# A mixture-of-experts block on one core: the first group through all experts unsorted, sorted chunks of two groups, layer norms on ScalarE, b2 as masked rows

## The diff under test

Group 0 is no longer sorted. For each expert (n) and each half of the group (i) it has four new steps: `firstup`, `firstrelu`, `firstdown`, `firstadd`; they use the banks MU and MD and the buffers `xT`, `hid` and `ysb` of the sorted tiles, so the first duo waits for the last of them. Three chunks of two groups remain, 69 tiles in 36 duos. The normalisations 1 and 3 become ScalarE activations with scale rstd and bias -mean*rstd, for which GpSimd makes two more small products; h2 is turned unscaled, and its scale and shift are applied as `h2T` is evicted. The bias b2 is one product of all tiles at a bank's start, with rows masked by expert, where each tile had one. `sgn` and one pass over the decays go. `ORDER` is new throughout; in it, the first steps `firstup` stand where group 2's levels begin, and the sorted tiles' first `tr.0` stands in group 6's levels, where before it stood in group 3's.

```diff
-CHUNKS = [[0], [1, 2], [3, 4], [5, 6]]
+CHUNKS = [[1, 2], [3, 4], [5, 6]]
...
+                elif step == "firstup":
...
+                    for j in range(HH):
+                        last = mm(MU[:, j * T:(j + 1) * T], w_own[:, n, j * P:(j + 1) * P], xT[:, i])
...
+                elif step == "firstdown":
...
+                    mm(MD[:, 0:T].rearrange("p (k d) -> p k d", k=TB), all_ones[0:PARTS],
+                       own_b2[:, n:n + 1].to_broadcast([PARTS, TB, D]), stop=False)
+                    pe.wait_ge(first_hid_ready, duo + 1)
+                    for k in range(TB):
+                        for j in range(HH):
+                            last = mm(MD[:, k * D:(k + 1) * D], hid[:, i, k, j], w_own[:, n, (HH + j) * P:(HH + j + 1) * P],
+                                      start=False, stop=k == TB - 1 and j == HH - 1)
...
                 elif step == "down":
...
+                    mm(MD[:, 0:size(n) * P], all_ones[0:PARTS], b2_rows.rearrange("p k d -> p (k d)"), stop=False)
...
-                        last = mm(o, rows.to_broadcast([PARTS, P]), b2_parts[:], start=False)
...
                 elif step == "alldown":
...
+                    mm((L0, L1)[p][:].rearrange("p (c d) -> p c d", c=NT), all_ones[0:PARTS],
+                       own_b2[:, n:n + 1].to_broadcast([PARTS, NT, D]), stop=False)
...
-                        last = mm(o, own_pick[:, n:n + 1].to_broadcast([PARTS, P]), b2_parts[:], start=False)
...
+                elif step == "firstadd":
...
+                        if n == 0:
+                            last = dve.tensor_scalar(sum_of, o, token_weight, None, ALU.mult)
+                        else:
+                            last = dve.scalar_tensor_tensor(sum_of, o, token_weight, sum_of, ALU.mult, ALU.add)
...
+                if step == "norm1":
+                    act.wait_ge(offset_ready[0], n + 1)
+                    wait(act, xn_ps, n)
+                    for t in range(NT):
+                        last = act.activation(xn[:, t], x_sb[:, n % XS, t], ACT.Identity, scale=rstd[:, 0, t:t + 1],
+                                              bias=offset[:, 0, t:t + 1])
```

More of the change, by code:

```diff
@@ L29 @@
[L29 to L82, removed]
-carry.7.2 wload.28 level.7.3 xT.27 level.7.4 carry.7.3 tr.28 store.23 copy.7.1 load.29 level.7.5 scatter.6.0 load.30
@@ L99 @@
-evict.40 store.40 up.42 allrelu.0 outstore.4 down.41 relu.42 tr.43 allup.1 xT.43 evict.41 store.41 up.43 allrelu.1
-down.42 relu.43 alldown.0 evict.42 store.42 down.43 allup.2 evict.43 store.43 logits.7 allrelu.2 alldown.1 choose.7
-gather.5.0 score.7 allup.3 weights.0 gather.5.1 add.0 allrelu.3 add.1 alldown.2 gather.5.2 allup.4 add.2 gather.5.3
-alldown.3 allrelu.4 gather.6.0 allup.5 add.3 gather.6.1 part.5 alldown.4 allrelu.5 both.5 gather.6.2 final.5 allup.6
-gather.6.3 add.4 outstore.5 alldown.5 allrelu.6 allup.7 add.5 part.6 alldown.6 allrelu.7 both.6 final.6 alldown.7
@@ L104 @@
-add.6 outstore.6 add.7 allfinal.0 outstore.7
+stats1.0 rstd.0.0 norm1.0 turn1.0 hT.0 keys.0 queries.0 kf.0 qsig.0 vg.0.0 qraw.0 vgc.0.0 decays.0 level0.0 vg.0.1
+copy0.0 level.0.2 vgc.0.1 stats1.1 level.0.3 carry.0.2 rstd.1.0 carry.0.3 level.0.4 copy.0.1 level.0.5 carry.0.4
+carry.0.5 level.0.6 copy.0.2 norm1.1 level.0.7 carry.0.6 carry.0.7 level.0.8 copy.0.3 level.0.9 carry.0.8 turn1.1
+carry.0.9 level.0.10 copy.0.4 hT.1 level.0.11 carry.0.10 carry.0.11 level.0.12 copy.0.5 keys.1 carry.0.12 level.0.13
@@ new lines @@
+carry.2.8 carry.2.9 vg.3.0 qsig.3 stats3.1 level.2.10 vgc.3.0 level.2.11 copy.2.4 rstd.1.2 firstup.0.1 carry.2.10
+carry.2.11 copy.2.5 level.2.12 firstrelu.0.1 qraw.3 level.2.13 carry.2.12 firstdown.0.1 copy6.2 carry.2.13 norm2.1
+decays.3 level.2.14 level.2.15 vg.3.1 copy7.2 carry.2.14 turn3.1 carry.2.15 vgc.3.1 firstup.1 h2.1 h2T.1 cross.2
+firstrelu.1 stats1.4 logits.1 ct.2 firstup.1.1 choose.1 rstd.4.0 level0.3 firstrelu.1.1 level.3.2 firstadd.0.1 score.1
+rank.1 copy0.3 norm1.4 mix.2 place.1 carry.3.2 level.3.3 og.2 level.3.4 stats2.2 turn1.4 turn2.2 hT.4 firstdown.1
@@ new lines @@
+cross.3 choose.2 rstd.5.0 ct.3 level0.4 firstadd.1.1 level.4.2 score.2 rank.2 copy0.4 norm1.5 level.4.3 carry.4.2
+place.2 firstdown.2 carry.4.3 copy.4.1 mix.3 firstrelu.3 table.0 level.4.4 level.4.5 turn1.5 firstup.3.1 hT.5 og.3
+scatter.1.0 numbers.0 stats2.3 turn2.3 keys.5 onT.3 carry.4.4 queries.5 carry.4.5 rstd.3.1 kf.5 copy.4.2 level.4.6
+firstadd.2 qsig.5 level.4.7 wog.3 carry.4.6 vg.5.0 carry.4.7 scatter.1.1 copy.4.3 out.3 vgc.5.0 qraw.5 decays.5
+level.4.8 level.4.9 scatter.1.2 firstdown.2.1 x2.3 vg.5.1 firstrelu.3.1 stats3.3 xload.7 scatter.1.3 vgc.5.1 firstup.4
@@ new lines @@
+firstrelu.6.1 level.5.15 firstdown.6 copy7.5 h2T.4 carry.5.15 firstup.7 decays.6 cross.5 firstrelu.7 logits.4
+firstadd.6 ct.5 stats1.7 firstup.7.1 firstdown.6.1 choose.4 rstd.7.0 level0.6 firstrelu.7.1 level.6.2 firstadd.6.1
+score.4 rank.4 copy0.6 firstdown.7 carry.6.2 place.4 table.1 level.6.3 mix.5 level.6.4 vg.6.0 og.5 scatter.3.0
+numbers.1 firstadd.7 turn2.5 vgc.6.0 stats2.5 tr.0 firstdown.7.1 onT.5 xT.0 scatter.3.1 carry.6.3 vg.6.1 copy.6.1
+level.6.5 vgc.6.1 carry.6.4 up.0 firstadd.7.1 norm1.7 scatter.3.2 carry.6.5 load.4 level.6.6 copy.6.2 tr.1 relu.0
@@ new lines @@
+level.6.7 load.5 carry.6.6 turn1.7 firstfinal.0 xT.1 level.6.8 rstd.5.1 hT.7 down.0 carry.6.7 outstore.0 copy.6.3 up.1
+scatter.3.3 evict.0 wload.4 carry.6.8 b2rows.1 level.6.9 relu.1 store.0 level.6.10 tr.2 keys.7 wog.5 xT.2 load.6
+carry.6.9 scatter.4.0 up.2 copy.6.4 kf.7 carry.6.10 out.5 relu.2 level.6.11 scatter.4.1 x2.5 level.6.12 tr.3 down.1
+stats3.5 xT.3 load.7 up.3 scatter.4.2 evict.1 wload.5 carry.6.11 copy.6.5 tr.4 relu.3 level.6.13 carry.6.12 store.1
+down.2 load.8 carry.6.13 copy6.6 rstd.5.2 xT.4 level.6.14 wload.6 level.6.15 evict.2 carry.6.14 up.4 copy7.6
@@ new lines @@
+carry.6.15 store.2 cross.6 relu.4 scatter.4.3 tr.5 down.3 load.9 norm2.5 queries.7 wload.7 ct.6 h2.5 turn3.5 xT.5
+evict.3 vg.7.0 h2T.5 store.3 up.5 qsig.7 vgc.7.0 qraw.7 logits.5 relu.5 decays.7 tr.6 down.4 xT.6 load.10 choose.5
+up.6 evict.4 wload.8 tr.7 relu.6 down.5 store.4 load.11 score.5 rank.5 wload.9 xT.7 level0.7 evict.5 place.5 store.5
+up.7 copy0.7 mix.6 relu.7 tr.8 og.6 down.6 xT.8 load.12 stats2.6 turn2.6 evict.6 wload.10 up.8 onT.6 rstd.6.1 store.6
+tr.9 relu.8 down.7 load.13 wog.6 xT.9 level.7.2 wload.11 evict.7 level.7.3 carry.7.2 out.6 carry.7.3 store.7 copy.7.1
@@ new lines @@
+up.9 x2.6 tr.10 relu.9 down.8 load.14 stats3.6 xT.10 level.7.4 evict.8 level.7.5 carry.7.4 store.8 rstd.6.2 up.10
+carry.7.5 copy.7.2 tr.11 relu.10 down.9 load.15 xT.11 level.7.6 norm2.6 level.7.7 carry.7.6 up.11 carry.7.7 evict.9
+copy.7.3 turn3.6 h2.6 store.9 relu.11 tr.12 down.10 load.16 h2T.6 level.7.8 xT.12 logits.6 evict.10 carry.7.8 store.10
+up.12 choose.6 tr.13 relu.12 down.11 load.17 xT.13 rank.6 evict.11 up.13 score.6 place.6 store.11 table.2 tr.14
+relu.13 down.12 load.18 xT.14 level.7.9 wload.16 evict.12 level.7.10 gather.1.0 carry.7.9 up.14 store.12 copy.7.4
@@ new lines @@
+numbers.2 carry.7.10 tr.15 relu.14 b2rows.2 down.13 scatter.5.0 xT.15 level.7.11 evict.13 level.7.12 up.15 carry.7.11
+copy.7.5 carry.7.12 tr.16 scatter.5.1 relu.15 down.14 xT.16 level.7.13 wload.17 evict.14 level.7.14 carry.7.13 copy6.7
+up.16 scatter.5.2 carry.7.14 wload.18 tr.17 relu.16 down.15 store.13 load.19 xT.17 store.14 level.7.15 scatter.5.3
+vg.7.1 wload.19 copy7.7 carry.7.15 tr.18 vgc.7.1 up.17 load.20 load.21 evict.15 load.22 scatter.6.0 xT.18 cross.7
+relu.17 store.15 down.16 ct.7 tr.19 evict.16 wload.20 up.18 xT.19 scatter.6.1 down.17 store.16 relu.18 load.23 tr.20
@@ new lines @@
+evict.17 wload.21 mix.7 xT.20 scatter.6.2 store.17 up.19 og.7 stats2.7 down.18 scatter.6.3 relu.19 tr.21 evict.18
+wload.22 turn2.7 xT.21 up.20 onT.7 store.18 gather.1.1 down.19 relu.20 tr.22 evict.19 wload.23 up.21 xT.22 gather.1.2
+load.24 down.20 relu.21 store.19 load.25 tr.23 load.26 evict.20 gather.1.3 up.22 xT.23 load.27 store.20 down.21
+relu.22 gather.2.0 tr.24 evict.21 up.23 load.28 xT.24 store.21 down.22 relu.23 gather.2.1 tr.25 part.1 up.24 load.29
+evict.22 rstd.7.1 both.1 relu.24 store.22 down.23 final.1 xT.25 gather.2.2 evict.23 up.25 store.23 outstore.1 tr.26
@@ new lines @@
+relu.25 down.24 load.30 wog.7 xT.26 wload.28 gather.2.3 evict.24 out.7 store.24 up.26 x2.7 gather.3.0 tr.27 relu.26
+down.25 stats3.7 load.31 xT.27 wload.29 evict.25 up.27 rstd.7.2 store.25 part.2 tr.28 down.26 load.32 relu.27 both.2
+gather.3.1 wload.30 xT.28 final.2 evict.26 up.28 norm2.7 store.26 gather.3.2 tr.29 down.27 outstore.2 relu.28 load.33
+turn3.7 xT.29 wload.31 evict.27 up.29 gather.3.3 h2T.7 store.27 tr.30 relu.29 down.28 load.34 gather.4.0 xT.30 allup.0
+wload.32 evict.28 store.28 up.30 gather.4.1 allrelu.0 tr.31 down.29 relu.30 load.35 gather.4.2 logits.7 xT.31 wload.33
@@ new lines @@
+evict.29 part.3 up.31 choose.7 store.29 tr.32 gather.4.3 relu.31 down.30 both.3 xT.32 allup.1 wload.34 evict.30
```

(119 more changed lines are left out.)

224 lines of the change are left out of this document (124 added, 100 removed).

## What the kernel has to compute

```python
h = layernorm(x) * (1 + ca) + sa                       # sa, ca, ga, sb, cb, gb from silu(c) @ wmod, per sequence
q, k, v = silu(h @ wq), sigmoid(h @ wk), h @ wv;  f = 1 - k
theta = cumsum(sign(f - 0.5)) * pi                     # q, k times cos, sin of theta
S = S * f + k v^T;  o = q S * scale                    # a gated scan along the tokens
x = x + ga * ((layernorm(o * sigmoid(h @ wg1 @ wg2)) * norm_w) @ wo)
h = layernorm(x) * (1 + cb) + sb
probs = softmax(h @ Wg);  the two best of 8 experts, scores normalised to sum 1
y_e = relu(h @ W1[e] + b1[e]) @ W2[e] + b2[e]          # 128 -> 256 -> 128
out = x + gb * sum_e score_e * y_e
```

## Baseline

| | before |
|---|---|
| median of three runs (lowest to highest) | 352.91 us (351.89 to 357.09) |
| profiled execution: time, span | 352.05 us, 350.3 us |
| mean granted TensorE clock | 0.921 of full |
| PE, PEld, DVE, ACT, POOL busy | 312.5, 257.8, 218.3, 149.1, 154.0 us |
| PE in 40 slices, tenths busy | 4677888878899999989899999995999999999994 |
| PEclk in 40 slices, tenths | 9995989668579999989999999999599999999999 |

### One profiled run, no edit

How to read it: one execution, slowest core, us unless ns; L and a number is a source line. 1 busy time by engine, 2 the same in 40 slices (tenths; PEclk the granted TensorE clock), 3 DMA queues, 4 the chain that set the end, 5 groups by cost and what they waited for, 6 DMA issues and landing times. The chain is left out here.

```text
span 350.3 us, 6890 instructions
## 1 busy us (share of the span) xinstructions
PE 312.5 (89%) x2039; PEld 257.8 (74%) x2039; DVE 218.3 (62%) x912; ACT 149.1 (43%) x438; POOL 154.0 (44%) x199
## 2 busy tenths in 40 slices
PE   4677888878899999989899999995999999999994
PEld 2355766765698898888799887894788887676662
DVE  2595889789769988958889835623005554214444
ACT  1223213113235554525644655751376666822340
POOL 4510121374021167727358823477771785017710
PEclk9995989668579999989999999999599999999999
DMA  7299501004003334232362963366776899302202
GB/s 209 95 409 364 221 0 31 7 33 116 0 15 122 99 107 122 69 90 69 114 196 90 274 174 102 97 203 187 251 197 181 236 277 265 103 24 53 75 24 60
DMA packets 47860, 46.97 MB, mean 134 GB/s; under 512 B 5096, under 2 KB 37712, under 8 KB 47312
## 3 DMA queue, kind: packets, MB, share of 16 engines
q1 hardware_dynamic: 44096, 38.80, 35.8%
q0 software_dynamic: 3584, 7.35, 6.9%
q10 hardware_dynamic: 144, 0.39, 0.4%
HBM read 32.07 MB, written 14.45 MB: 133 GB/s over the span
## 5 line engine op out<-in xcount | busy, mean ns | idle before, releaser
L465 POOL DMA_INDIRECT back<-rows_out,row_idx x56 | 54.4, 971 | 48.4 <-issue 34.6
L882 PE MATMUL L<-qk 128*128 128x64 f32 (+3 forms) x420 | 59.3, 281 | 6.1 <-DVE qk L693 4.8
L455 POOL DMA_INDIRECT rows_in<-h,row_idx x56 | 55.4, 989 | 20.7 <-issue 15.5
L882 PEld LDWEIGHTS L<-qk 128*128 128x128 f32 (+2 forms) x420 | 53.8, 196 | 12.5 <-DVE qk L693 7.3
L693 DVE TENSOR_TENSOR qk<-qk,decay 128x256 f32<-128x256 f32 x96 | 39.6, 437 | 36.1 <-PE L L882 35.8
L431 POOL TENSOR_TENSOR var_eps<-mean_var,eps 128x4 f32<-128x4 f32 x24 | 5.9, 248 | 108.0 <-DVE mean_var L638 107.8
L882 PE MATMUL MD<-wbuf,hid 128*128 128x128 f32 x208 | 36.3, 300 | 2.0 <-ACT ysb L547 2.0
L541 ACT ACTIVATE hid<-MU,wbuf 128x128 f32<-128x128 f32 x104 | 29.9, 369 | 19.0 <-PE MU L882 19.0
L882 PE MATMUL MU<-xT,wbuf 128*128 128x128 f32 x208 | 29.9, 287 | 3.2 <-issue 2.7
L882 PEld LDWEIGHTS MD<-wbuf,hid 128*128 128x128 f32 x208 | 28.9, 201 | 4.1 <-issue 2.3
L882 PEld LDWEIGHTS MU<-xT,wbuf 128*128 128x128 f32 x208 | 26.8, 198 | 5.6 <-issue 4.5
(11 more groups left out here) (212 smaller groups left out, 592.0 us busy)
## 6 DMA issues: line engine op xcount, KB each, us to landing
wbuf<-in_L_ffn_packed_dram SPq DMA_DIRECT2D x52, 257.0 KB, 3.2
xs<-rows_in SPq DMA_DIRECT2D x40, 128.0 KB, 2.4
rows_out<-ysb SPq DMA_DIRECT2D x40, 128.0 KB
rows_in<-zeros SPq DMA_DIRECT2D x16, 192.0 KB, 8.3
w_own<-in_L_ffn_packed_dram SPq DMA_DIRECT2D x1, 2056.0 KB, 16.5
x_sb<-in_L_attn_x_dram SPq DMA_DIRECT2D x8, 256.0 KB, 3.0
out_dram<-res SPq DMA_DIRECT2D x7, 256.0 KB, 2.7
ga_t<-mod_rows_dram SPq DMA_DIRECT2D x1, 1024.0 KB, 4.7
```

The source lines that it names most:

```text
L455: pool.indirect_dma_start(out=rows_in[chunk % 2], out_offset=bass.IndirectOffsetOnAxis(ap=row_idx[:, n, i, k:k + 1], axis=0), in_=h2[:, n ...
L465: pool.indirect_dma_start(out=back[:, n % 2, i, k], out_offset=None, in_=rows_out[chunk], in_offset=bass.IndirectOffsetOnAxis(ap=row_idx[: ...
L882: return pe.matmul(o, lhsT, rhs, start=start, stop=stop)
```

## Timing with the edit

New time over old: 0.9463, so faster.

The changed kernel takes 331.91 us (median of 4 runs, 331.60 to 336.55) where the kernel before took 352.40 us beside it. The ratio is 0.9463, with a 95% interval from 0.9355 to 0.9572: faster by 5.4%, about 19 us (20.5 us between the medians). The profiled execution has a span of 330.4 us; the mean granted clock rose from 0.921 to 0.968 of full, and TensorE's busy time fell from 312.5 to 292.2 us, about as much as the span.

What follows compares the result with a forecast made beforehand. The prediction took TensorE to bound the kernel from about 100 us on: its work some 4 us less, 5 to 8 us from clock and idle time about repaid, the end 7 us shorter. It forecast 341 us, between 331 and 350.

Steps and rivals of the forecast that it cites:

- TensorE bounds the kernel from about 100 us on, so the sum is of TensorE's work: From about 100 us on, TensorE, busy 24.46 of 25 us, sets the time; its work falls by some 4 us.
- The bias, 9 us in sorted duos and 7 in dense experts: One wide bias product replacing those per tile gives back 9 us in 36 sorted duos, 7 us in eight dense experts.
- The first group's products as 32 us of cost: Group 0's unsorted expert steps cost TensorE 16 times 0.89 + 0.89 + 0.25, about 32 us.
- The 20 us of the eight sorted duos fewer: Eight fewer sorted duos, at 2.5 us of TensorE's work each, give 20 us back.
- The better clock and the idle time, 5 to 8 us, about repaid by more work ahead of the last down product: First group's early products gain 5 to 8 us; these and fewer row waits about repay 5 to 8 us more TensorE work.
- the stretch that was named: From 75 to 100 us, TensorE busy 22.08 us at clock 0.64: first group's products should keep the clock up there.
- VectorE stays off the path: VectorE loses the norms, gains 32 additions and does not set the time; no size given.
- The end, 31.5 us from the last down product because the gathers take over: After the last down product, gathers of groups 5 and 6 set the end: 31.5 us with the store, 7 us less.
- The way to slower, first steps stalling the scan's queues and sorted tiles starting late: First steps stall the scan's in-order queues, late sorted tiles pile work ahead of the gathers: 361 us; slower had chance 0.08.

## Review

### Why the prediction was right in direction and short in size

The main cause of the 19 us: TensorE and VectorE stand near their limits together in the stretch of the scan (24.46 and 23.75 of 25 us from 100 to 125 us in the kernel before), so that time saved on one of them is mostly waited away (with the masked bias alone, 12.7 us less busy time on TensorE came with 9.5 us more idle time); the change relieves both, and puts the first group's expert work where TensorE waited or ran at the low clock. No part does it alone. The first group unsorted with its new order, without the other two, took 352.4 us (ratio 0.998); with the norms (normalisations 1 and 3) on ScalarE added 348.3 (0.988), with the masked bias (one wide product instead of one for each tile) added 344.5 (0.980), with both 331.9 (0.946). By the ratios that is 3.4 and 6.4 us singly and 18 us together. Norms, bias and the rest in the old order, group 0 sorted, took 351.8 us (1.002). There TensorE waited 15.1 us for normalised rows, in the changed kernel 3.8, since other work stands behind the normalisations, whose chain over GpSimd and ScalarE is longer (two more GpSimd products of 0.2 us each, and 0.48 us for 128 columns where it was 0.37); whether a new order with group 0 still sorted would do the same is not shown.

Counted on TensorE, the gain looks like this. An estimate of its work at full clock is its busy time multiplied by the granted clock, summed over stretches of 5 us. The changed kernel has 287 us of such work where there were 290, and idles 38 us in both; what went is the time that its products took longer at the low clock, 5 us where it was 22. With norms, bias and the rest in the old order the work is 17 us less, but TensorE idles 14 us more. With the new order and the first group unsorted, but norms and bias as before, the sorted tiles start at 175.3 us and their last down product 142.3 us later; in the changed kernel at 162.4 us, and 136.4 us later.

- **"TensorE bounds the kernel from about 100 us on, so the sum is of TensorE's work": wrong.** The work was summed well, about 4 us less forecast and 3 by the estimate, but the time did not follow it. With the masked bias alone put into the kernel before, TensorE was busy 12.7 us less and the last down product started at 310.7 us, where it had been. A 98% share of busy time in a stretch did not show that TensorE set its length: VectorE was at 23.75 of 25 us in the same stretch, and over the whole run each waited for the other (TensorE 4.8 us for VectorE's decayed products, VectorE 35.8 us for TensorE's).
- **The bias, 9 us in sorted duos and 7 in dense experts: near in work, and in time only in the changed kernel.** A sorted duo saves 0.2 us, 7 us for the 36, and a dense expert 0.9, 7 us for the eight. Put back in the changed kernel, the first group's down steps included, one product per tile cost 14.8 us; the wide product put into the kernel before by itself was worth 2.4.
- **The first group's products as 32 us of cost: right in work, wrong in time.** Left out of the changed kernel (group 0's output then is its input to the experts alone), 208 product records fewer, they took 30 us of work by the estimate, but the time was 333.3 us, no less. Their net price is nil where they stand, between the steps of the scan. The 20 us of the eight sorted duos fewer were not measured by themselves.
- **"The better clock and the idle time, 5 to 8 us, about repaid by more work ahead of the last down product": too small.** The last down product ends at 299.45 us, 12 us earlier than before, where the sum had no gain at all. The clock was 1.00 from 50 to 100 us against 0.77 and 0.64, and group 2 left the scan 14 us earlier. That the first group's products hold the clock up is seen in the runs, but not in the stretch that was named. Without them TensorE was busy 20.12 of 25 us from 75 to 100 us, where it was busy all 25.00 with them, and the clock was 1.00 in both; from 100 to 125 us it was busy 18.80 against 23.23 us, at 0.93 against 1.00, and from 125 to 150 us 21.36 against 23.54 us, at 0.66 against 1.00. Over the whole run the mean clock was 0.889 to 0.904 without them and 0.949 to 0.970 with them. In all, the low clock cost 20 us more and idling 11 by the estimate (2 of the 20 ahead of 60 us, where none of them runs yet), and the time was the same within 1%, as their own 30 us were gone too. What sets the clock is not shown: the changed kernel's was 1.00 from 225 to 250 us too, with TensorE busy 20.46 of 25 us. A better clock alone is not the gain: with group 0 unsorted in the new order, but norms and bias as before, the clock was 0.88 and 1.00 from 50 to 100 us, and the time 352.4 us.
- **"VectorE stays off the path": wrong, and a miss with no term in the sum.** With norms 1 and 3 put back on VectorE the kernel took 344.5 us, 11.7 us more by the ratios, and TensorE's waits for VectorE's decayed products grew from 5.3 to 11.6 us (to 7.8 with the bias per tile put back as well).
- **The end, 31.5 us from the last down product because the gathers take over: right.** It is 330.4 - 299.45 = 30.95 us, 8 us less than the 38.8 of before, and the chain runs through 16 gathers on GpSimd.
- **The way to slower, first steps stalling the scan's queues and sorted tiles starting late: not seen in the time.** The sorted tiles did start late, at 162.4 us against 101.6, but the scan's groups came earlier, group 5 by 20 us, and the last down product 12 us earlier, so no work piled up ahead of the gathers.

So 341 us came out 9 us too high, and 331.9 lies at the lower edge of the range, 331 to 350. The gain at the end was sized rightly, 7 us forecast and 8 measured; the 12 us ahead of it were missed, since they were looked for in TensorE's sum and not in the two engines together. The prediction's terms give 352.9 - 7 = 346 us: no term accounts for the other 5 us down to 341, so the forecast came nearer than its reasoning. By the row at hand, 23.75 beside 24.46 of 25 us, VectorE's 9 us of normalisation 1 were worth a term of their own.

### What to carry to other kernels

When two engines are both near full in the same stretch (here busy 24.46 and 23.75 of 25 us), a saving on either alone may show little: here 0.1% (normalisation 1 off VectorE) and 0.7% (the shorter bias on TensorE) in the old order, 1.0% (both normalisations) and 1.8% (the bias) in the new one, where both together gave 5.2%. Test them together, and price each by taking it back from the finished kernel. A step that moves to an idle engine can get a longer chain (here two more GpSimd products of 0.2 us each, and 0.48 us where it took 0.37 for 128 columns), so it may need a new place in the in-order queues: the same code was 4.3% slower or equal by the place of two steps, and part of a 5.4% gain with a new order. Before pricing work that is moved, ask which engine holds the stretch it moves to: some 30 us of products cost nothing, net, in stretches where without them VectorE was busy 23.19 and 23.48 of 25 us and TensorE 20.12 and 18.80, and then 21.36 at a clock of 0.66.
